# Attention key tile: the third score matmul is moved between the maxima, the fourth behind them

## The chip, the cores and the metric

The kernel runs on one core of one Trainium2 chip. The metric is device time in microseconds, as the median of several runs; the core has TensorE (PE, with its weight loads as PEld), VectorE (DVE), ScalarE (ACT), GpSimd (POOL) and SyncE (SP), which run side by side and meet at semaphores. PE writes to PSUM banks, of which ACT and DVE read.

## The reference

A decoder layer over 2048 tokens of width 256. Three parts stand one after the other: a banded attention, a cross-attention of 16 heads (16 wide) over 1601 context rows, and a feed-forward block that begins with a self-attention of 16 heads over the 2048 tokens and ends with a routed expert layer. The change lies in the two softmax attentions:

```python
# cross-attention: 1601 keys
attn = jax.nn.softmax(jnp.einsum('bhqd,bhkd->bhqk', qh, kh) * scale, axis=-1)
out = jnp.einsum('bhqk,bhkd->bhqd', attn, vh)
# self-attention of the feed-forward block: 2048 keys
scores = jnp.einsum('bqhd,bkhd->bhqk', q, k) * scale
probs = jax.nn.softmax(scores, axis=-1)
attn = jnp.einsum('bhqk,bkhd->bqhd', probs, v).reshape(B, T, D_MODEL)
```

## The kernel before

Both attentions are made by one piece of code, the class Attention and its three writers, one each for PE, ACT and DVE. Queries are taken in 4 groups of 512, heads in 4 sets of four, so an attention has 16 steps (group g, head set h). In a step the keys are gone through in tiles of 128: 13 key tiles in cross-attention, 16 in self-attention. The order of PE is written out by hand in `step`, and each engine executes its own instructions in the order written; before an instruction the code puts waits on semaphores.

What PE does in a key tile:

- **Scores** (L639): four matmuls, one for each head, keys by 512 queries, into three PSUM banks in turn. Head 0 and 2 use rows 0 to 63 of the array (j = 0), head 1 and 3 rows 64 to 127 (j = 1). Score k waits for the exponential (L729, ACT) of score k-3, which frees its bank (L636).
- **Maxima** (L626): for a later pair of heads the maximum over all keys of each query is needed ahead of time. Such a matmul gives 128 queries by a quarter of the keys (401 columns in cross-attention, 512 in self-attention), and DVE reduces it (L747). They too have three banks in turn: each waits for the reduction of the maximum three before it (L624). They alternate between array rows 0 to 47 (j = 0) and 64 to 111 (j = 1). A step has 64 of them: four in each key tile of self-attention, five in those of cross-attention but for the first, which has four. The last step of each attention has none left to do. In self-attention the last maximum of a key tile always has j = 1; in cross-attention it has j = 0 in tiles 1, 3, 5, 7, 9 and 11, and j = 1 in tiles 2, 4, 6, 8, 10 and 12.
- **Sums** (L649): probabilities times values of the key tile before, for four heads, each on its own 32 columns of the array, in fp32 (two passes each). They wait for all four exponentials of that earlier tile.
- In some tiles a **build** behind the sums (L612: queries turned for a coming job; tiles 1, 5, 7, 12 in cross-attention, 1, 6, 8, 14 in self-attention), read out by ACT (L712), or the turning of the sums (L657; tile 2).

ACT makes the four exponentials of a key tile in order of the heads. DVE reduces the maxima in order.

Of the kernel before, what the change touches and what calls it, by code (L numbers as in the profile page):

```python
# [5 lines left out]
def decoder_layer_kernel(nc, io, out):  # L6
# [25 lines left out]
    with ctx:  # L32
# [97 lines left out]
        def some(t, least=1):  # L130

            return not isinstance(t, int) or t >= least
# [441 lines left out]
        def max_bank_of(r, u, j):  # L574
            return max_bank[(2 * UNITS * r + 2 * u + j) % 3]

        def build_count(kind, n):

            if isinstance(n, int) and (kind, n) in (("qa", 0), ("qb", JOBS - 1)):
                return 1 if n == 0 else 2 * JOBS  # L580
            return 2 * n if kind == "qa" else 2 * n + 3

        def exists(n):
            return not isinstance(n, int) or n < JOBS

        def steps(eng, step):


            step(0, 0)
            with eng.Fori(0, NG - 1) as g:  # L590
                for h in range(1, 4):
                    step(g, h)
                step(g + 1, 0)
            for h in range(1, 4):
                last = step(NG - 1, h)
            return last

        def before(g, h):

            return (g, h - 1) if h else None if isinstance(g, int) and g == 0 else (g - 1, 3)  # L600
# [3 lines left out]
        def attention_tensor(pe, at):  # L604
            z = at.s

            def build(kind, g, r):
                n, pair, tile0 = 8 * g + r, r % 8, 4 * g + 4 * (r // 8)
                if kind == "qb":
                    pe.wait_ge(z["job"], n + 1)  # L610
                for q in range(GRP):
                    last = pe.matmul(misc[:, q * P:(q + 1) * P], q_op[:, tile0 + q, pair * P:(pair + 1) * P], ident16[:, :],  # L612
                                     start=True, stop=True)
                last.then_inc(z["q_ps"], 1)

            def maxima(g, r, u, j):
                n, pair, (k0, width) = 8 * g + r, r % 8, at.chunks[u % 4]
                if u == 0 and j == 0:
                    pe.wait_ge(z["q_op"], build_count("qa", n))
                before = 2 * (UNITS * n + u) + j - 2  # L620
                if (r, u, j) == (2, AHEAD // 2, 0):
                    before = before + 2
                if some(before):
                    pe.wait_ge(z["max"], before)  # L624
                rows = slice(SLOT * j, SLOT * j + MROW)
                pe.matmul(max_bank_of(r, u, j)[:, 0:width], q_max[rows, r % 2, (u // 4) * P:(u // 4 + 1) * P],  # L626
                          k_op[rows, pair, k0:k0 + width], start=True, stop=True,
                          tile_position=(SLOT * j, 0)).then_inc(z["max_ps"], 1)

            def scores(g, h, kt, head):  # L630
                m, k = at.tiles[kt][1], at.unit_at(h, kt, head)
                pair, j = head // 2, head % 2
                if kt == 0 and j == 0:
                    pe.wait_ge(z["q_op"], build_count("qb", 8 * g + 2 * h + pair))
                if k >= 3:
                    pe.wait_ge(z["exp"], 4 * at.n * 4 * g + k - 2)  # L636
                elif k == 0 and before(g, h):
                    pe.wait_ge(z["exp"], 4 * at.n * 4 * g)
                pe.matmul(score_bank[k % 3][0:m, :], k_op[SLOT * j:SLOT * (j + 1), 2 * h + pair, kt * P:kt * P + m],  # L639
                          q_exp[SLOT * j:SLOT * (j + 1), h % 2, pair, :],  # L640
                          start=True, stop=True, tile_position=(SLOT * j, 0)).then_inc(z["score"], 1)

            def sums(g, h, kt):
                m, it = at.tiles[kt][1], 4 * g + h
                pe.wait_ge(z["exp"], 4 * (at.n * it + kt + 1))
                if kt == 0 and before(g, h):
                    pe.wait_ge(z["o_sb"], it)
                for head in range(4):
                    last = pe.matmul(o_bank[32 * head:32 * head + 32, :], v_aug[0:m, kt, 4 * h + head, :],  # L649
                                     prob[0:m, at.unit_at(h, kt, head) % 8, :],  # L650
                                     start=kt == 0, stop=kt == at.n - 1, tile_position=(0, 32 * head))
                last.then_inc(z["pv"], 1)

            def turn_sums(g, h):
                pe.wait_ge(z["o_sb"], 4 * g + h + 1)
                for q in range(GRP):
                    last = pe.transpose(misc[:, q * P:(q + 1) * P], o_sb[:, q * P:(q + 1) * P], ident[:, :])  # L657
                last.then_inc(z["oT"], 1)

            for i, (kind, r) in enumerate(FIRST_BUILDS):  # L660
                if i:
                    pe.wait_ge(z["q_op"], i)
                build(kind, 0, r)
                if i in (1, 3):
                    for u in range(0 if i == 1 else 2, UNITS):
                        for j in range(2):
                            maxima(0, i // 2, u, j)
                    for u in range(2 if i == 1 else AHEAD // 2):
                        for j in range(2):
                            maxima(0, i // 2 + 1, u, j)  # L670
            pe.wait_ge(z["q_op"], len(FIRST_BUILDS))

            def step(g, h):
                it, last_step = 4 * g + h, before(g, h)
                free = (z["q_op"], build_count("qb", 8 * g + 2 * h + 1))
                for kt, m in at.tiles:


                    todo = [[m for m in at.maxima_at(h, kt, head) if exists(8 * g + m[0])] for head in range(4)]
                    for pair in range(2):  # L680
                        scores(g, h, kt, 2 * pair)
                        scores(g, h, kt, 2 * pair + 1)
                        for r, u, j in todo[2 * pair] + todo[2 * pair + 1]:
                            maxima(g, r, u, j)
                    if kt:
                        sums(g, h, kt - 1)
                    elif last_step:
                        sums(*last_step, at.n - 1)
                    if kt in at.builds_at(h):
                        kind, r = at.builds_at(h)[kt]  # L690
                        if exists(8 * g + r):
                            pe.wait_ge(*free)
                            build(kind, g, r)
                            free = (z["q_op"], build_count(kind, 8 * g + r))
                    if kt == 2 and last_step:
                        pe.wait_ge(*free)
                        turn_sums(*last_step)
                        free = (z["out"], it + 1)
                return free

            free = steps(pe, step)
            sums(NG - 1, 3, at.n - 1)
            pe.wait_ge(*free)
            turn_sums(NG - 1, 3)
# [642 lines left out]
```

## Time and profile before

| | us |
|---|---|
| median of 3 runs | 1984.55 (1983.95 to 1996.08) |
| the profiled execution's own time | 1989.2 |
| its span, first to last instruction | 1987.5 |
| PE busy in the span | 1696.3 |
| DVE busy | 1475.8 |
| ACT busy | 1241.1 |

The profiled execution is 4.65 us above the median, and 1.7 us of its time lie outside its span. The mean granted clock of TensorE in it is 0.936 of full speed. A row of matmuls in the timeline begins at its first matmul; "x2" are two that follow each other closely, and a matmul's row is longer than the distance at which the next can follow, as matmuls are pipelined.

### The profile page before, as it was taken

To read this page: it belongs to the slowest core of one execution; us is meant where nothing else is said; L and a number is where in the kernel's file an instruction comes from. 1 tells how busy PE (TensorE), PEld (TensorE's weight loads), DVE (VectorE), ACT (ScalarE), POOL (GpSimd) and SP (SyncE) were. 2 spreads that over 40 slices of the span, in tenths; PEclk is the share of its full clock that TensorE was granted. 3 is DMA by queue.
4 is the path that set the end of the run, shared out by engine and by line. 5 is a ranking of instruction groups with operands and counts; after the bars stand their busy time and mean duration, and the time that the engine had idled before them with its cause. 6 is when DMAs were issued, how large, how long until landed. Compare 5 with 4: busy or idle time off the path is not lost.

```text
span 1987.5 us, 36246 instructions
## 1 busy us (share of the span) xinstructions
PE 1696.3 (85%) x10557; PEld 669.5 (34%) x10557; DVE 1475.8 (74%) x3018; ACT 1241.1 (62%) x2530; POOL 141.7 (7%) x183
## 2 busy tenths in 40 slices
PE   7998888888888888878698888888888888875997
PEld 6752222222222222225312222222222222223896
DVE  5788788868868888516688888888888888625454
ACT  1151677767766777644317777777777777762664
POOL 2100000000000000013300000000000000012343
PEclk9995899989989999869859999999999999995999
DMA  5000000000000000000100000000000000033111
GB/s 144 6 28 1 1 1 1 1 2 2 1 3 1 1 2 1 1 0 1 42 0 1 1 1 1 2 1 1 1 2 1 1 1 1 1 116 115 46 53 38
DMA packets 25813, 31.22 MB, mean 16 GB/s; under 512 B 6556, under 2 KB 22494, under 8 KB 25630
## 3 DMA queue, kind: packets, MB, share of 16 engines
q1 hardware_dynamic: 22894, 21.85, 3.7%
q0 software_dynamic: 2736, 7.08, 1.2%
q8 instruction: 97, 1.59, 0.3%
q14 instruction: 86, 0.70, 0.1%
HBM read 22.63 MB, written 6.68 MB: 15 GB/s over the span
## 4 chain that ended last, share of the span: by engine, by line
PE 66%; ACT 14%; DVE 12%; issue 6%; ACTq 1%; DMA 0%; DVEq 0%; POOL 0%; SPq 0%; POOLq 0%
PE bank L649 24%; PE s_pair L639 16%; ACT p_arena L729 12%; DVE neg_max L747 6%; PE bank L626 6%; PE s_pair L1023 4%; PE bank L1041 3%; PE s_pair L626 3%; PE bank L612 2%; PE s_pair L186 2%; PE bank L657 1%; PE bank L176 1%; PE s_pair L816 1%; PE s_pair L360 1%; DVE q_arena L456 1%
## 5 line engine op out<-in xcount | busy, mean ns | idle before, releaser
L729 ACT ACTIVATE p_arena<-s_pair 128x512 f32<-128x512 f32 (+1 forms) x1856 | 957.7, 604 | 269.8 <-PE s_pair L639 269.7
L747 DVE TENSOR_REDUCE neg_max<-bank 128x1 f32<-128x512 f32 (+2 forms) x1360 | 808.0, 625 | 131.5 <-PE bank L626 89.6
L639 PE MATMUL s_pair<-q_exp,k_op 64*128 64x512 f16 (+1 forms) x1856 | 543.2, 394 | 178.9 <-ACT p_arena L729 157.0
L649 PE MATMUL bank<-p_arena,v_aug 128*32 128x512 f32 (+1 forms) x3712 | 507.9, 620 | 0.1
L747 DVE TENSOR_REDUCE neg_max<-s_pair 128x1 f32<-128x512 f32 (+2 forms) x688 | 429.8, 625 | 70.5 <-PE bank L626 46.5
L626 PE MATMUL bank<-k_op,q_max 48*128 48x512 f16 (+2 forms) x1360 | 426.5, 377 | 5.8 <-DVE neg_max L747 0.8
L639 PEld LDWEIGHTS s_pair<-q_exp,k_op 64*128 64x128 f16 (+1 forms) x1856 | 132.9, 94 | 741.6 <-ACT p_arena L729 638.1
L626 PE MATMUL s_pair<-k_op,q_max 48*128 48x512 f16 (+2 forms) x688 | 259.3, 377 | 3.8 <-DVE neg_max L747 1.4
L626 PEld LDWEIGHTS bank<-k_op,q_max 48*128 48x128 f16 x1360 | 116.7, 95 | 102.3 <-DVE neg_max L747 84.5
L712 ACT ACTIVATE q_exp<-bank 128x512 f16<-128x512 f32 x64 | 38.2, 597 | 121.3 <-PE bank L612 121.3
L649 PEld LDWEIGHTS bank<-p_arena,v_aug 128*32 128x32 f32 (+1 forms) x3712 | 73.7, 109 | 102.7 <-ACT p_arena L729 66.2
L758 DVE RECIPROCAL rden<-bank 128x16 f32<-128x16 f32 x32 | 8.2, 258 | 106.6 <-PE bank L657 106.6
L626 PEld LDWEIGHTS s_pair<-k_op,q_max 48*128 48x128 f16 x688 | 65.4, 95 | 54.3 <-DVE neg_max L747 46.0
L1023 PE MATMUL s_pair<-q_arena 128*128 128x128 f32 x608 | 73.3, 280 | 3.4 <-ACT q_arena L1064 2.9
L1023 PEld LDWEIGHTS s_pair<-q_arena 128*128 128x128 f32 x608 | 72.8, 197 | 4.9 <-issue 3.1
L1041 PE MATMUL bank<-q_arena 128*128 128x256 f32 x304 | 68.8, 379 | 2.4 <-issue 2.4
L712 ACT ACTIVATE q_max<-bank 128x512 f16<-128x512 f32 x64 | 38.2, 597 | 49.8 <-PE bank L612 49.8
L612 PEld LDWEIGHTS bank<-ident,q_arena 128*128 (+1 forms) x512 | 30.6, 101 | 111.2 <-issue 105.3
L798 POOL COPY p_arena<-attn_tok 128x256 f32 (+1 forms) x16 | 7.7, 484 | 793.4 <-DVE attn_tok L760 791.7
L1041 PEld LDWEIGHTS bank<-q_arena 128*128 128x128 f32 x304 | 56.3, 190 | 9.6 <-issue 2.8
L612 PE MATMUL bank<-ident,q_arena 128*128 128x128 f16 x512 | 53.7, 231 | 5.5 <-ACT q_max L712 1.4
L1260 POOL MEMSET q_arena<- 128x256 f16 x1 | 1.2, 1236 | 776.5 <-DVE attn_tok L760 776.5
(183 smaller groups left out, 1242.4 us busy)
## 6 DMA issues: line engine op xcount, KB each, us to landing
k_op<-in_L_ffn_W SPq DMA_DIRECT2D x1, 4096.0 KB, 13.0
v_aug<-in_L_ffn_W SPq DMA_DIRECT2D x1, 4096.0 KB, 24.6
res_rows<-x_sb SPq DMA_DIRECT2D x1, 2048.0 KB, 7.5
x_rows<-src_sb SPq DMA_DIRECT2D x4, 512.0 KB, 5.3
x_sb<-in_x SPq DMA_DIRECT2D x1, 1536.0 KB, 10.6
p_arena<-in_ctx SPq DMA_DIRECT2D x12, 128.0 KB, 2.0
q_arena<-in_L_attn_W_qkv SPq DMA_DIRECT2D x1, 768.0 KB, 5.4
x_sb<-in_x SPq DMA_DIRECT2D x1, 512.0 KB, 3.8
```

The source lines that it names most:

```text
L176: last = pe.matmul(bank(6)[:, part * P:(part + 1) * P], band_qk[:, keys, KC + k, :], band_qk[:, q, k, :], start=k == 0, stop=k == KC - 1)
L186: pe.matmul(bank(2 + q)[:, f * P:(f + 1) * P], w_band[:, k, f * P:(f + 1) * P], xT[:, q, k, :], start=k == 0, stop=k == KC - 1)
L360: last = pe.matmul(bank(1)[:, 0:C], aT[:, (r - 1) % 2, k, :], st.front[:, k, :], start=k == 0, stop=k == KC - 1)
L612: last = pe.matmul(misc[:, q * P:(q + 1) * P], q_op[:, tile0 + q, pair * P:(pair + 1) * P], ident16[:, :], start=True, stop=True)
L626: pe.matmul(max_bank_of(r, u, j)[:, 0:width], q_max[rows, r % 2, (u // 4) * P:(u // 4 + 1) * P], k_op[rows, pair, k0:k0 + width], start=Tr ...
L639: pe.matmul(score_bank[k % 3][0:m, :], k_op[SLOT * j:SLOT * (j + 1), 2 * h + pair, kt * P:kt * P + m], q_exp[SLOT * j:SLOT * (j + 1), h % ...
L649: last = pe.matmul(o_bank[32 * head:32 * head + 32, :], v_aug[0:m, kt, 4 * h + head, :], prob[0:m, at.unit_at(h, kt, head) % 8, :], start= ...
L712: act.activation(dest, misc, ACT.Copy).then_inc(z["q_op"], 1)
L729: act.activation(prob[0:m, k % 8, :], score_bank[k % 3][0:m, :], ACT.Exp, scale=SCALE).then_inc(z["exp"], 1)
L747: dve.tensor_reduce(neg_max[:, r % 2, u // 4, j, u % 4:u % 4 + 1], max_bank_of(r, u, j)[:, 0:width], AX.X, ALU.max, negate=True).then_inc( ...
L1023: last = pe.matmul(bank(2 * q + c // 4)[:, (c % 4) * P:(c % 4 + 1) * P], w1_use[:, k, c * P:(c + 1) * P], xsT[:, q, k, :], start=k == 0, s ...
L1041: last = pe.matmul(bank(5 + q)[:, 0:C], hidden[:, q, c, :], w2_use[:, c, :], start=c == 0, stop=c == FC - 1)
```

## The change

In a key tile PE issued two scores, the first half of the maxima, two scores, the other half of the maxima, then the sums. It now issues two scores, the first half of the maxima, the third score, the other half of the maxima, the fourth score, then the sums. Which maxima belong to which half, all banks, all waits and all counts stay. The order of DVE, ACT, POOL and SP is the same as before.

```diff
--- before.py
+++ after.py
@@ -677,11 +677,11 @@
 
 
                     todo = [[m for m in at.maxima_at(h, kt, head) if exists(8 * g + m[0])] for head in range(4)]
-                    for pair in range(2):
-                        scores(g, h, kt, 2 * pair)
-                        scores(g, h, kt, 2 * pair + 1)
-                        for r, u, j in todo[2 * pair] + todo[2 * pair + 1]:
-                            maxima(g, r, u, j)
+                    for head in range(4):
+                        scores(g, h, kt, head)
+                        if head in (1, 2):
+                            for r, u, j in todo[2 * head - 2] + todo[2 * head - 1]:
+                                maxima(g, r, u, j)
                     if kt:
                         sums(g, h, kt - 1)
                     elif last_step:
```

PE, self-attention, first step, key tile 8, before. `s_pair0` holds score banks 0 and 1, `s_pair1` score bank 2 and a bank of the maxima, `bank4` and `bank5` the other maxima, `bank6` the sums:

```order
L639 MATMUL s_pair1<-q_exp,k_op 128x512 [waits selfa_exp]
L639 MATMUL s_pair0<-q_exp,k_op 128x512 [waits selfa_exp]
L626 MATMUL bank5<-k_op,q_max 128x512 [waits selfa_max]
L626 MATMUL s_pair1<-k_op,q_max 128x512 [waits selfa_max]
L639 MATMUL s_pair0<-q_exp,k_op 128x512 [waits selfa_exp]
L639 MATMUL s_pair1<-q_exp,k_op 128x512 [waits selfa_exp]
L626 MATMUL bank4<-k_op,q_max 128x512 [waits selfa_max]
L626 MATMUL bank5<-k_op,q_max 128x512 [waits selfa_max]
L649 MATMUL bank6<-p_arena,v_aug 32x512 [waits selfa_exp]
L649 MATMUL bank6<-p_arena,v_aug 32x512 x3
```

and now:

```order
L639 MATMUL s_pair1<-q_exp,k_op 128x512 [waits selfa_exp]
L639 MATMUL s_pair0<-q_exp,k_op 128x512 [waits selfa_exp]
L626 MATMUL bank5<-k_op,q_max 128x512 [waits selfa_max]
L626 MATMUL s_pair1<-k_op,q_max 128x512 [waits selfa_max]
L639 MATMUL s_pair0<-q_exp,k_op 128x512 [waits selfa_exp]
L626 MATMUL bank4<-k_op,q_max 128x512 [waits selfa_max]
L626 MATMUL bank5<-k_op,q_max 128x512 [waits selfa_max]
L639 MATMUL s_pair1<-q_exp,k_op 128x512 [waits selfa_exp]
L649 MATMUL bank6<-p_arena,v_aug 32x512 [waits selfa_exp]
L649 MATMUL bank6<-p_arena,v_aug 32x512 x3
```

The second score of the second pair has moved behind the last two maxima, and is now the last matmul ahead of the sums.

PE, cross-attention, first step, key tile 7, which has two maxima in the first half and three in the second, before:

```order
L639 MATMUL s_pair0<-q_exp,k_op 128x512
L639 MATMUL s_pair1<-q_exp,k_op 128x512
L626 MATMUL bank4<-k_op,q_max 128x401
L626 MATMUL bank5<-k_op,q_max 128x401
L639 MATMUL s_pair0<-q_exp,k_op 128x512 x2
L626 MATMUL s_pair1<-k_op,q_max 128x401
L626 MATMUL bank4<-k_op,q_max 128x401
L626 MATMUL bank5<-k_op,q_max 128x398
L649 MATMUL bank6<-p_arena,v_aug 32x512 x4
```

and now:

```order
L639 MATMUL s_pair0<-q_exp,k_op 128x512
L639 MATMUL s_pair1<-q_exp,k_op 128x512
L626 MATMUL bank4<-k_op,q_max 128x401
L626 MATMUL bank5<-k_op,q_max 128x401
L639 MATMUL s_pair0<-q_exp,k_op 128x512
L626 MATMUL s_pair1<-k_op,q_max 128x401
L626 MATMUL bank4<-k_op,q_max 128x401
L626 MATMUL bank5<-k_op,q_max 128x398
L639 MATMUL s_pair0<-q_exp,k_op 128x512
L649 MATMUL bank6<-p_arena,v_aug 32x512 x4
```

The fourth score has moved past three maxima here.

## Rows read from the trace of the kernel before

**Rows 1.** The page: busy time, share of the span and instructions of each engine.
```profile
PE 1696.3 (85%) x10557; PEld 669.5 (34%) x10557; DVE 1475.8 (74%) x3018; ACT 1241.1 (62%) x2530; POOL 141.7 (7%) x183
```

**Rows 2.** The page: the chain that ended last, by line.
```profile
PE bank L649 24%; PE s_pair L639 16%; ACT p_arena L729 12%; DVE neg_max L747 6%; PE bank L626 6%; PE s_pair L1023 4%; PE bank L1041 3%; PE s_pair L626 3%; PE bank L612 2%; PE s_pair L186 2%; PE bank L657 1%; PE bank L176 1%; PE s_pair L816 1%; PE s_pair L360 1%; DVE q_arena L456 1%
```

**Rows 3.** Who waited for whom: engine, line, releaser, us, times, longest.
```profile
PE s_pair L639 <- ACT p_arena L729: 157.0, 433, 0.7
...
PEld bank L626 <- DVE neg_max L747: 84.5, 246, 0.7
```

**Rows 4.** Timeline, one plain key tile of self-attention: start, us, engine, line, operation.
```profile
1206.48 0.39 PE L639 MATMUL s_pair<-q_exp,k_op 64*128 64x512 f16 x2
...
1206.71 0.38 PE L626 MATMUL s_pair<-k_op,q_max 48*128 48x512 f16 x1
...
1206.93 0.38 PE L639 MATMUL s_pair<-q_exp,k_op 64*128 64x512 f16 x1
1206.98 2.07 ACT L729 ACTIVATE p_arena<-s_pair 128x512 f32<-128x512 f32 x4 [0.64 <-PE s_pair L639]
1207.12 0.69 DVE L747 TENSOR_REDUCE neg_max<-s_pair 128x1 f32<-128x512 f32 x1 [0.23 <-PE bank L626]
...
1207.63 0.39 PE L639 MATMUL s_pair<-q_exp,k_op 64*128 64x512 f16 x1 [0.33 <-ACT p_arena L729]
...
1207.73 0.38 PE L626 MATMUL bank<-k_op,q_max 48*128 48x512 f16 x1
...
1207.87 0.39 PE L626 MATMUL s_pair<-k_op,q_max 48*128 48x512 f16 x1
...
1208.19 1.07 PE L649 MATMUL bank<-p_arena,v_aug 128*32 128x512 f32 x8
...
1209.18 0.39 PE L639 MATMUL s_pair<-q_exp,k_op 64*128 64x512 f16 x2
```

**Rows 5.** Timeline, self-attention, a key tile that follows a build.
```profile
1223.79 0.39 PE L639 MATMUL s_pair<-q_exp,k_op 64*128 64x512 f16 x2
...
1225.03 0.39 PE L639 MATMUL s_pair<-q_exp,k_op 64*128 64x512 f16 x1 [0.42 <-ACT p_arena L729]
...
1225.57 1.07 PE L649 MATMUL bank<-p_arena,v_aug 128*32 128x512 f32 x8
```

**Rows 6.** Timeline, PE and DVE apart, key tile 7 of a cross-attention step.
```profile
308.02 0.39 PE L639 MATMUL s_pair<-q_exp,k_op 64*128 64x512 f16 x2
...
309.18 0.39 PE L639 MATMUL s_pair<-q_exp,k_op 64*128 64x512 f16 x1 [0.38 <-ACT p_arena L729]
...
309.73 0.34 PE L626 MATMUL bank<-k_op,q_max 48*128 48x398 f16 x1
310.00 1.07 PE L649 MATMUL bank<-p_arena,v_aug 128*32 128x512 f32 x8
311.00 0.40 PE L612 MATMUL bank<-ident,q_arena 128*128 128x128 f16 x4
```

**Rows 7.** Timeline of DVE in that key tile of cross-attention.
```profile
308.62 0.58 DVE L747 TENSOR_REDUCE neg_max<-s_pair 128x1 f32<-128x401 f32 x1 [0.48 <-PE bank L626]
309.11 1.11 DVE L747 TENSOR_REDUCE neg_max<-bank 128x1 f32<-128x401 f32 x2
```

**Rows 8.** Timeline of PE, self-attention's last step, which has no maxima.
```profile
1747.57 0.60 PE L639 MATMUL s_pair<-q_exp,k_op 64*128 64x512 f16 x3
...
1748.96 1.06 PE L649 MATMUL bank<-p_arena,v_aug 128*32 128x512 f32 x8
1749.95 0.39 PE L639 MATMUL s_pair<-q_exp,k_op 64*128 64x512 f16 x2
```

**Rows 9.** One stretch: us, busy of PE to POOL, granted clock, DMA share, GB/s.
```profile
833.00:864.00 31.00, 28.49 (x103) 4.13 (x100) 0.68 (x2) 16.93 (x34) 0.00 (x0) 0.51 0.00 1
```

**Rows 10.** The chain in order of time, cross-attention's last step.
```profile
846.65 1.86 PE bank L649 x8
...
850.35 0.99 PE bank L649
```

## Prediction

> **What bounds the kernel now.** First the page's busy times: PE 1696.3 us, DVE 1475.8, ACT 1241.1 of a span of 1987.5 [rows 1]. No engine is full, so the time is a chain that passes from one to another. The chain that ended last, by line, says where: sums (L649) 24%, scores (L639) 16%, exponentials (L729) 12%, reductions (L747) 6%, maxima (L626) 6% and 3% [rows 2]. Then who waited for whom: scores on PE wait for exponentials, 157.0 us in 433 times, and maxima for reductions, 84.5 us in 246 for one group [rows 3]. So both attentions are bound by a loop that closes once in a key tile, and the timeline of one tile must tell which wait in it ends last.
>
> I call the scores s0 to s3, the sums V, and in self-attention the four maxima mA to mD. Times count from s0. In a plain tile of self-attention [rows 4] s0 and s1 start at 0, mA and mB at 0.23, s2 at 0.45. ACT begins at 0.50, and its first exponential (0.60, as s3 shows by starting right behind it) lets s3 start at 1.15. DVE begins on mA at 0.64 and takes 0.69, so it ends at 1.33. That bank is the one mD needs, and mD starts at 1.39. V starts at 1.71 and the next s0 at 2.70. Two paths thus meet at mD, 0.01 to 0.02 apart: over ACT (s3 at 1.15, mC 0.10 later, mD 0.14 behind it) and over DVE (1.33 and some 0.06 for the semaphore). From mD on all is PE: 0.32 to V, 0.99 to the next s0.
>
> In cross-attention a tile has five maxima, and the last, mE, waits for the reduction of the second. There the paths lie far apart [rows 6, 7]: s3 starts at 1.16, but the second reduction starts at 1.09 and takes about 0.58 (the first one's length), to 1.67 or so, and mE starts at 1.71, V at 1.98, what follows V at 2.98. DVE alone sets this loop.
>
> Where ACT has read a build first, its exponentials come 0.10 late. Such a tile in self-attention has s3 at 1.24 and V at 1.78 [rows 5]: there ACT's path is later than DVE's.
>
> **The change part by part.** Nothing is added or removed, and no other engine's order moves. Only s3 moves, from ahead of the last two or three maxima to behind them.
>
> What it takes off the path: mC and mD no longer queue behind s3, so the wait for the first exponential does not hold them. In a plain tile of self-attention that gains nothing, since mD still needs the bank that DVE frees at 1.33. mC moves up, to 0.67 (behind s2 in the same half of the rows, 0.22 as from mA to s2 [rows 4]), but DVE reduces in order, and two reductions of up to 0.69 each keep it from 0.64 until 1.9 or so, so this too gains nothing. In cross-attention mE stays at 1.71 for the same reason. The wait of s3 for its exponential is then over when s3's turn comes, and costs nothing.
>
> What it puts on the path: s3 now stands between the last maximum and V. What that costs depends on the half of the array's rows. Two matmuls in one half follow at 0.22 for 512 columns (mA to s2 [rows 4]), which is 0.17 for 401 columns by proportion. In the other half the next may overlap; the nearest row is mC behind s3, which had itself just waited: 0.10 [rows 4]. From a last matmul of 512 columns to V it is 0.32 (mD to V [rows 4]), from one of about 400 it is 0.27 [rows 6].
>
> - Self-attention, plain tile: mD at 1.39, s3 at 1.61, V at 1.93 where it was 1.71. That is 0.21 to 0.22; I take 0.21. There are 11 such tiles in a step.
> - Self-attention, the 5 tiles in a step in which V stood at about 1.78 [rows 5] (tiles 1, 2, 7, 9 and 15, each next to one where ACT also read a build or the sums): V goes to 1.92 as well, so 0.14. The gain on ACT's path is real here, 0.07, and taken off in this number.
> - Cross-attention, six tiles in which the last maximum has j = 1, as s3 has: 0.17 + 0.32 in place of 0.27, so 0.22.
> - Cross-attention, six tiles in which it has j = 0: 0.10 + 0.32 in place of 0.27, so 0.15.
> - Cross-attention, tile 0 has four short maxima, and its last waits only for the first reduction (0.60 and 0.58, so 1.18 [rows 7]), about when s3 had its turn (1.16). Here ACT's path set V, gain and loss about cancel, and I take 0.
>
> Each delay of V passes on whole: the next s0, or the build, starts 0.99 to 1.00 behind V [rows 4, 6, 8], and ACT and DVE have idle time ahead of each tile (0.64 and 0.23 us in the tile of rows 4). A fourth exponential that starts later, by about 0.15, ends at 2.7, ahead of the next s0 at 2.92, and its first reader comes later still. DVE's order stays, and its fourth reduction ends by 3.40 at the latest (four of 0.69 from 0.64), 0.48 us into the next tile, where mC asks for that bank at 0.67.
>
> The last step of each attention has no maxima and keeps its order: a tile there takes 2.38 us from s0 to s0 [rows 8], before as after. So 15 steps of 16 count, twice.
>
> Sum: self-attention 15 x (11 x 0.21 + 5 x 0.14) = 15 x 3.01 = 45 us; cross-attention 15 x (6 x 0.22 + 6 x 0.15) = 15 x 2.22 = 33 us; together 78 us. The profiled execution would go from 1989.2 to 2067; it lies 4.65 us above the median, and so the median goes from 1984.55 to **2063 us**, 4% slower.
>
> The step from mE to s3 in the other half has a rule against it. The Trainium skill, "TensorE: Matmul & The Clock Gate", section "The mechanism" of its part on row and column tiling, says that matmuls in different row groups start some 4 ns apart. The trace agrees where both stand ready (s0 and s1 are one row "x2" of 0.39 us, as wide as a single matmul [rows 4]), but not behind a wait, where 0.10 us lie between s3 and mC. By the page the six tiles would cost 0.05 in place of 0.15, an estimate of 9 us less in all, 2054.
>
> **The rivals.**
>
> *Cheap step (inside the range).* After the wait for DVE, s3 in the same half could follow mD at 0.10 and not at 0.22, if what counts is the issue and not the columns. Then a self-attention tile costs 0.10 and 0.03, a cross-attention tile 0.15: 15 x (1.1 + 0.15 + 1.8) = 46 us, 2030. Against it: mA to s2 is 0.22 in each tile.
>
> *No cost.* s3 is hidden beside the last maximum as s1 is beside s0: self-attention 0, cross-attention 0.05 for the wider last matmul, 15 x 12 x 0.05 = 9 us, 1994. For it: the pairs "x2" [rows 4]. Against it: such a pair is one of each half, while mD and s3 have j = 1 both.
>
> *Faster.* If the first exponential and not DVE is what holds mD, then the change sets maxima free. Its bound is a tile without any: V at 1.39 [rows 8], and with mD out of the way early, s3 at 1.15 and V at 1.47. Against 1.71 that is 0.24 in 15 x 16 tiles, 58 us, so 1927. It decides by which of the two paths into mD ends last; the rows have them 0.01 to 0.02 apart, so the measured tile doesn't refute it alone. What does is DVE's end at 1.33: mD cannot start before it, whatever ACT does. A gain needs DVE to end earlier, and its start at 0.64 hangs on mA, which does not move.
>
> *The clock falls.* A tile that is 7% longer with the same work leaves PE idler. PE's granted clock is 0.51 for 31 us in cross-attention's last step [rows 9], where PE has no maxima to fill it; there a V takes 1.86 us and a tile 3.70 [rows 10], against 0.99 and 2.38 at full clock [rows 8]. Ahead of that fall PE had done such thin tiles. If each of the 16 steps of cross-attention got 14 more us at the lower level, 1.2 GHz, that is some 4 tiles each at 0.87 for V alone: 16 x 4 x 0.87 = 56 us on top, 2119. Against it: the plain tiles of self-attention's last step are as thin and run at full clock [rows 8].
>
> The same page's section "A second HAM failure mode: psum-queue depth-cycling" says that short idle times between groups of matmuls can make the clock swing between its levels; the trace agrees in so far as it has that one stretch at 0.51, and by that rule the time would be this rival's.
>
> **How the numbers follow.** Forecast with its own small variants, 2045 to 2085: 0.70. Cheap step: 0.12. Clock: 0.08. No cost: 0.05. Faster: 0.05. The range from 2027 to 2100 holds the first two whole, and what of the clock rival is partial. About 1% is what a measurement of this kernel can tell from no change (20 us). Faster by over 1%: 0.05. Within 1%: 0.05. Slower by over 1%: 0.90.
>
> **What the profile after would show.** In a plain tile of self-attention s0 to s0 at 2.92 in place of 2.70, with mC near 0.67, mD unchanged at 1.39, s3 0.22 behind it, V 0.32 behind that. In cross-attention mE unchanged at 1.71 and what follows V at 3.13 to 3.20. The wait of scores for exponentials falls from 157.0 us to near nothing; that of maxima for reductions grows. Busy times of DVE and ACT stay at 1476 and 1241, and the last step keeps 2.38. The prediction is wrong if mD starts before 1.39, if s3 starts less than 0.2 us behind mD, or if V no longer stands 0.32 behind the last score. It also fails if the stretches of low clock become more.

## The result, and the profile after

The changed kernel takes 2066.04 us (median of 4 runs, 2054.95 to 2071.76) against 1984.25 us for the kernel before (4 runs). The ratio is 1.0394, 95% interval 1.0333 to 1.0454: 4% slower. Its profiled execution took 2071.76 us, with a span of 2070.0 us and a mean granted clock of 0.932.

The page's busy times and the chain by line, which answer to [rows 1, 2]:

```profile
PE 1757.1 (85%) x10557; PEld 668.5 (32%) x10557; DVE 1470.2 (71%) x3018; ACT 1273.1 (62%) x2530; POOL 141.0 (7%) x183
...
PE bank L649 23%; DVE neg_max L747 17%; PE s_pair L639 12%; PE bank L626 9%; PE s_pair L626 4%; PE s_pair L1023 3%; PE bank L1041 3%; PE bank L612 2%; PE s_pair L186 1%; ACT p_arena L729 1%; PE s_pair L816 1%; PE bank L657 1%; PE bank L176 1%; PE s_pair L360 1%; DVE q_arena L456 1%
```

PE is busy for 61 us more without one matmul more, as the last maxima and s3 overlap less (with the halves swapped, below, they overlap again and PE is busy for 1672.4 us). DVE is as busy as before (1470.2 against 1475.8 us). In the chain the exponentials (L729) have gone from 12% to 1%, and the reductions (L747) have come from 6% to 17%.

Who waited for whom, which answers to [rows 3]:

```profile
PEld bank L626 <- DVE neg_max L747: 315.9, 485, 1.1
...
PE s_pair L639 <- ACT p_arena L729: 13.8, 32, 0.7
```

Scores on PE waited 157.0 us for exponentials before and wait 13.8 now; one group of maxima waited 84.5 us for reductions and waits 315.9 now.

A plain key tile of self-attention (key tile 4 of the fifth step), in order of time, which answers to [rows 4]:

```profile
1273.69 0.39 PE L639 MATMUL s_pair<-q_exp,k_op 64*128 64x512 f16 x2
...
1274.19 2.13 ACT L729 ACTIVATE p_arena<-s_pair 128x512 f32<-128x512 f32 x4 [0.80 <-PE s_pair L639]
1274.33 1.29 DVE L747 TENSOR_REDUCE neg_max<-bank 128x1 f32<-128x512 f32 x2 [0.44 <-PE bank L626]
1274.36 0.38 PE L626 MATMUL s_pair<-k_op,q_max 48*128 48x512 f16 x1
...
1275.08 0.39 PE L626 MATMUL bank<-k_op,q_max 48*128 48x512 f16 x1 [0.35 <-DVE neg_max L747]
1275.16 0.09 PEld L639 LDWEIGHTS s_pair<-q_exp,k_op 64*128 64x128 f16 x1
1275.31 0.38 PE L639 MATMUL s_pair<-q_exp,k_op 64*128 64x512 f16 x1
...
1275.61 1.07 PE L649 MATMUL bank<-p_arena,v_aug 128*32 128x512 f32 x8
...
1276.61 0.39 PE L639 MATMUL s_pair<-q_exp,k_op 64*128 64x512 f16 x2
```

Counted from s0: mC at 0.67, mD at 1.39, s3 at 1.62, the sums at 1.92, the next s0 at 2.92. The exponentials are one row of 2.13 us instead of 2.07, since the fourth now waits for its score. The chain that ended last, in the same tile, tells why mD stands where it stood:

```profile
1274.34 0.69 DVE neg_max L747
1275.03 0.05 issue
1275.08 0.39 PE bank L626
```

It goes over the reduction (0.69), the 0.05 us between its end and mD, and mD, and from there over s3 and the sums. Before, the same view of the tile of [rows 4] went over the first exponential and s3; that path ended 0.01 to 0.02 us behind the one over the reduction:

```profile
1206.98 0.61 ACT p_arena L729
...
1207.63 0.39 PE s_pair L639
```

A tile of self-attention with a build, PE alone. Like all of self-attention's tiles but the one behind the turning of the sums (tile 3, 2.12), it has its sums at 1.92; in a tile of the kind of [rows 5] they stood at 1.78:

```profile
1285.71 0.39 PE L639 MATMUL s_pair<-q_exp,k_op 64*128 64x512 f16 x2
...
1287.63 1.06 PE L649 MATMUL bank<-p_arena,v_aug 128*32 128x512 f32 x8
```

Cross-attention, key tile 7 (the last maximum, inside the row "x2", uses rows 0 to 47 and s3 the other half), PE and its weight loads, which answers to [rows 6]:

```profile
398.05 0.39 PE L639 MATMUL s_pair<-q_exp,k_op 64*128 64x512 f16 x2
...
399.28 0.82 PE L626 MATMUL bank<-k_op,q_max 48*128 48x401 f16 x2 [0.28 <-DVE neg_max L747]
...
399.76 0.09 PEld L626 LDWEIGHTS bank<-k_op,q_max 48*128 48x128 f16 x1 [0.39 <-DVE neg_max L747]
399.84 0.09 PEld L639 LDWEIGHTS s_pair<-q_exp,k_op 64*128 64x128 f16 x1
399.85 0.38 PE L639 MATMUL s_pair<-q_exp,k_op 64*128 64x512 f16 x1
400.16 1.06 PE L649 MATMUL bank<-p_arena,v_aug 128*32 128x512 f32 x8
...
401.16 0.40 PE L612 MATMUL bank<-ident,q_arena 128*128 128x128 f16 x4
```

The last maximum is released at 1.71, as before; the fourth score starts at 1.80 and the sums at 2.11 instead of 1.98; what follows stands at 3.11 instead of 2.98. In key tile 4 of the same step both are in the upper half; the row 389.93 is the weight load of the last maximum, and DVE's row begins 0.37 us behind the first maximum (388.45):

```profile
388.22 0.39 PE L639 MATMUL s_pair<-q_exp,k_op 64*128 64x512 f16 x2
...
388.45 0.34 PE L626 MATMUL bank<-k_op,q_max 48*128 48x401 f16 x2
...
388.82 1.06 DVE L747 TENSOR_REDUCE neg_max<-bank 128x1 f32<-128x401 f32 x2 [0.60 <-PE bank L626]
...
389.93 0.09 PEld L626 LDWEIGHTS bank<-k_op,q_max 48*128 48x128 f16 x1 [0.39 <-DVE neg_max L747]
...
390.12 0.38 PE L639 MATMUL s_pair<-q_exp,k_op 64*128 64x512 f16 x1
...
390.42 1.07 PE L649 MATMUL bank<-p_arena,v_aug 128*32 128x512 f32 x8
```

There the last maximum is released at 1.71 as before, s3 starts at 1.90, the sums at 2.20, the next tile at 3.20.

### The profile page after: what moved, and what is told of

It reads as the page before. It is cut to its first block, busy times and chain, and to the rows that moved or that the text cites. A ratio compares the mean times of both kernels' runs of the same rounds, so it can differ in the third digit from the quotient of the medians.

```text
span 2070.0 us, 36246 instructions
## 1 busy us (share of the span) xinstructions
PE 1757.1 (85%) x10557; PEld 668.5 (32%) x10557; DVE 1470.2 (71%) x3018; ACT 1273.1 (62%) x2530; POOL 141.0 (7%) x183
## 4 chain that ended last, share of the span: by engine, by line
PE 66%; DVE 23%; issue 6%; ACT 3%; DVEq 1%; DMA 0%; POOL 0%; SPq 0%; POOLq 0%; ACTq 0%
PE bank L649 23%; DVE neg_max L747 17%; PE s_pair L639 12%; PE bank L626 9%; PE s_pair L626 4%; PE s_pair L1023 3%; PE bank L1041 3%; PE bank L612 2%; PE s_pair L186 1%; ACT p_arena L729 1%; PE s_pair L816 1%; PE bank L657 1%; PE bank L176 1%; PE s_pair L360 1%; DVE q_arena L456 1%
## 5 line engine op out<-in xcount | busy, mean ns | idle before, releaser
L729 ACT ACTIVATE p_arena<-s_pair 128x512 f32<-128x512 f32 (+1 forms) x1856 | 989.2, 601 | 315.7 <-PE s_pair L639 298.7
L747 DVE TENSOR_REDUCE neg_max<-bank 128x1 f32<-128x512 f32 (+2 forms) x1360 | 804.6, 624 | 180.3 <-PE bank L626 117.1
L626 PE MATMUL bank<-k_op,q_max 48*128 48x512 f16 (+2 forms) x1360 | 447.7, 378 | 115.8 <-DVE neg_max L747 99.0
L747 DVE TENSOR_REDUCE neg_max<-s_pair 128x1 f32<-128x512 f32 (+2 forms) x688 | 429.1, 624 | 98.0 <-PE bank L626 70.3
L626 PEld LDWEIGHTS bank<-k_op,q_max 48*128 48x128 f16 x1360 | 117.3, 96 | 345.6 <-DVE neg_max L747 315.9
```

The source lines that it names most:

```text
L729: act.activation(prob[0:m, k % 8, :], score_bank[k % 3][0:m, :], ACT.Exp, scale=SCALE).then_inc(z["exp"], 1)
L747: dve.tensor_reduce(neg_max[:, r % 2, u // 4, j, u % 4:u % 4 + 1], max_bank_of(r, u, j)[:, 0:width], AX.X, ALU.max, negate=True).then_inc( ...
```

## Experiments

All times are medians of 4 executions or more, and each ratio is to the kernel before timed on the same chip. The experiments ran on two chips, where the kernel before took 1984.75 us (self-attention alone, the swapped halves, the short reductions) and 1985.15 us (the others). A "plain tile" is a self-attention tile without a build, with none ahead of it.

### The new order in one attention alone

This edit is shown against the kernel before; "..." marks lines left out of a fence.

```diff
-                    for pair in range(2):
-                        ...
+                    late = at.n == 16          # second kernel: at.n == 13
+                    for head in range(4):
+                        scores(g, h, kt, head)
+                        if head in ((1, 2) if late else (1, 3)):
+                            half = 0 if head == 1 else 2
+                            for r, u, j in todo[half] + todo[half + 1]:
+                                maxima(g, r, u, j)
```

Self-attention alone. Expected:

> The new order in self-attention alone, cross-attention as before. The theory (the fourth score stands behind the last maximum, which DVE releases at 1.39 us in the tile, and delays the sums): 11 tiles of a step by 0.21 and 5 by 0.14 us, 15 steps, so 45 us over the kernel before, about 2029 us; a plain tile 2.92 us, cross-attention tiles as before (2.98). Rival (the loss is mostly in more time at the low clock, which falls in cross-attention): well under 45 us, 1995 to 2010.

Measured: 2034.9 us, ratio 1.0235 (1.0172 to 1.0299), so 47 us (34 to 59), where 45 was expected. Plain tiles are 2.92, cross-attention tiles 2.98.

Cross-attention alone. Expected:

> The new order in cross-attention alone, self-attention as before. The theory: 33 us by the sum on record, 31 with the 0.08 us that the changed kernel shows behind a maximum of the other half (six tiles by 0.22 and six by 0.13, 15 steps), so about 2016 us. With self-attention alone at 45 to 50 us the two add up to the whole change. Rival (the two halves of the change are not independent, one makes the clock fall in the other): 20 us away from that.

Measured: 2023.92 us, ratio 1.0178 (1.0111 to 1.0245). By the ratio that is 35 us (22 to 49), in line with the 31 to 33 expected. The two add to 4.1% where the whole change has 3.9%, so no effect of one half of the change on the other shows; the intervals leave room for one of some 20 us.

### The halves of the maxima swapped

```diff
-                rows = slice(SLOT * j, SLOT * j + MROW)
+                w = 1 - j
+                rows = slice(SLOT * w, SLOT * w + MROW)
-                          tile_position=(SLOT * j, 0)).then_inc(z["max_ps"], 1)
+                          tile_position=(SLOT * w, 0)).then_inc(z["max_ps"], 1)
-                dve.tensor_reduce(neg_max[:, r % 2, u // 4, j, u % 4:u % 4 + 1], ...
+                dve.tensor_reduce(neg_max[:, r % 2, u // 4, 1 - j, u % 4:u % 4 + 1], ...
```

This is on top of the changed kernel. The last line keeps each reduced maximum in the place of its head, as the other rows hold the other head. Expected:

> The changed kernel with the maxima's halves of the array's rows swapped, so that in each self-attention tile the last maximum uses rows 0 to 47 and the fourth score rows 64 to 127; in cross-attention six tiles of a step gain that and six lose it. The theory (the price of the step is the columns of a matmul in the same half, 0.22 us; in the other half the score follows after 0.08 us, as in the changed kernel's cross-attention): sums at 1.79 instead of 1.92 us in a plain self-attention tile, 13 to 14 hundredths in 240 tiles, so 32 us less than the changed kernel, about 2034 us; cross-attention the same. Rival (what counts is the place in the issue order, whatever the half): 2066 us, the fourth score still 0.22 us behind the last maximum.

Measured: 2040.96 us, ratio to the kernel before 1.025 (1.0178 to 1.0321), which lies below the changed kernel's interval (1.0333 to 1.0454). By the medians that is 25 us less than the changed kernel, of 32 expected. Its lines are shifted by one (L640 scores, L627 maxima, L650 sums). PE in a plain tile:

```profile
1418.90 0.39 PE L640 MATMUL s_pair<-q_exp,k_op 64*128 64x512 f16 x2
...
1420.29 0.39 PE L627 MATMUL bank<-k_op,q_max 48*128 48x512 f16 x1 [0.57 <-DVE neg_max L748]
1420.37 0.38 PE L640 MATMUL s_pair<-q_exp,k_op 64*128 64x512 f16 x1
1420.69 1.06 PE L650 MATMUL bank<-p_arena,v_aug 128*32 128x512 f32 x8
```

The last maximum is at 1.39 as ever, s3 now 0.08 behind it instead of 0.23, the sums at 1.79, the next tile at 2.78. The order of issue is the changed kernel's, and only the half has changed: 0.14 of the 0.22 us that the tile had become longer is the wait of s3 for a matmul in its own half. The part that remains, 0.08, is what the place behind the last maximum costs in either half. Tile by tile at full clock, self-attention is 32 us shorter than in the changed kernel, as expected, and cross-attention the same within 1 us. From the first score to the last it is 35 us shorter in the one and 6 us longer in the other, where this execution has 89 us at 1.2 GHz against 71.

### Short reductions, under both orders

```diff
-                dve.tensor_reduce(neg_max[...], max_bank_of(r, u, j)[:, 0:width], AX.X, ALU.max,
+                dve.tensor_reduce(neg_max[...], max_bank_of(r, u, j)[:, 0:128], AX.X, ALU.max,
```

Both kernels leave out of each maximum the columns from 128 on. The order before. Expected:

> The kernel before, with each reduction of a maximum reading 128 columns instead of 401 or 512: the part left out is the rest of the keys in the maxima; all matmuls stay. DVE's reduction then takes some 0.3 us instead of 0.57 to 0.69. The theory: in a self-attention tile the path over ACT (fourth score at 1.15, last maximum 0.24 behind) takes over where DVE's ended, so 2.68 to 2.70 us, nearly as before; in cross-attention the last maximum moves from 1.71 to about 1.50 us, so 180 tiles lose 0.2 us; together about 1940 us. Rival (DVE does not hold the last maximum): 1980 us or more.

The changed order. Expected:

> The changed kernel with the same reductions of 128 columns (the rest of the keys is left out of the maxima). The theory says that the sign turns: the last maximum is released near 1.0 us in a self-attention tile, the fourth score stands at 1.22, the sums at 1.54 instead of 1.70, so 0.15 us less in 240 tiles than the kernel before with the same reductions; in cross-attention the sums at 1.60 to 1.70 instead of 1.77; together some 55 to 60 us faster than that kernel, about 1885 us. Rival (the new order costs 0.2 us a tile by its place alone, whenever DVE is done): 70 to 80 us slower than that kernel, about 2020 us.

Measured: 1897.76 us (ratio 0.9551, 0.9472 to 0.9629) and 1826.98 us (0.9197, 0.9138 to 0.9257). The two intervals lie apart, and the changed order is now the faster one by 71 us, where I expected 55 to 60. Both kernels are faster than expected in all, by 42 and 58 us. Of that, 31 us are work that the sum had left out: the maxima that are made ahead of each attention's first step wait for their reductions too (12 us less in the profiles ahead of cross-attention, 19 ahead of self-attention). Another 9 or so, in the order before, are key tile 3 of each step, whose reductions come late behind the result of the step before: it went from 3.21 to 2.65 us in cross-attention and from 2.90 to 2.69 in self-attention, where the sum had 0.2 and next to nothing. In the changed order the sums of cross-attention came at 1.54 to 1.63, earlier than the 1.60 to 1.70 expected. What is left, some us, is not isolated. The order before, a plain tile:

```profile
1282.94 0.39 PE L639 MATMUL s_pair<-q_exp,k_op 64*128 64x512 f16 x2
...
1283.58 0.29 DVE L747 TENSOR_REDUCE neg_max<-bank 128x1 f32<-128x128 f32 x1 [1.17 <-PE s_pair L626]
...
1284.09 0.39 PE L639 MATMUL s_pair<-q_exp,k_op 64*128 64x512 f16 x1 [0.33 <-ACT p_arena L729]
...
1285.62 0.39 PE L639 MATMUL s_pair<-q_exp,k_op 64*128 64x512 f16 x2
```

The first reduction takes 0.29 us instead of 0.69 now, but the tile still takes 2.68, since s3 waits for the exponential until 1.15 and the maxima stand behind it (mD at 1.38). The changed order:

```profile
1235.68 0.39 PE L639 MATMUL s_pair<-q_exp,k_op 64*128 64x512 f16 x2
...
1236.67 0.09 PEld L626 LDWEIGHTS bank<-k_op,q_max 48*128 48x128 f16 x1 [0.45 <-DVE neg_max L747]
...
1236.90 0.38 PE L639 MATMUL s_pair<-q_exp,k_op 64*128 64x512 f16 x1
...
1237.20 1.06 PE L649 MATMUL bank<-p_arena,v_aug 128*32 128x512 f32 x8
...
1238.20 0.39 PE L639 MATMUL s_pair<-q_exp,k_op 64*128 64x512 f16 x2
```

The weight load of the last maximum stands at 0.99, s3 at 1.22, the sums at 1.52, the next s0 at 2.52. So the new order does free the maxima from the exponential: with short reductions the tile gains 0.16 us by it, although s3 stands 0.23 behind the last maximum here too. With full reductions DVE holds the last maximum until 1.39 all the same. The sign of the change hangs on which of the two is late.

### The fourth score ahead of the last maximum

`first` and `second` are the two halves of a tile's maxima.

```diff
+                    scores(g, h, kt, 2)
+                    for r, u, j in second[:-1]:
+                        maxima(g, r, u, j)
+                    scores(g, h, kt, 3)
+                    for r, u, j in second[-1:]:
+                        maxima(g, r, u, j)
```

Expected:

> The fourth score only moved ahead of the last maximum of the tile, so behind one maximum of the second half (two in the cross-attention tiles that have three there) and no longer directly ahead of the sums. The theory (it costs only what stands behind the last maximum, since DVE releases that one): in a plain self-attention tile the fourth score at 1.15, the last maximum at 1.39, the sums at 1.71 us, a tile of 2.70; cross-attention tiles 2.98; together the time of the kernel before, 1984 us within 10. Rival (each maximum that the fourth score is moved past costs its share): about half of the loss or more, 2025 us.

Measured: 1979.2 us (median of 10), ratio 0.9976 (0.9938 to 1.0014): no difference from the kernel before, and tile by tile both attentions sum to the same within 0.3 us. PE in a plain tile:

```profile
1368.50 0.39 PE L639 MATMUL s_pair<-q_exp,k_op 64*128 64x512 f16 x2
...
1369.65 0.39 PE L639 MATMUL s_pair<-q_exp,k_op 64*128 64x512 f16 x1
1369.89 0.39 PE L626 MATMUL bank<-k_op,q_max 48*128 48x512 f16 x1
1370.21 1.07 PE L649 MATMUL bank<-p_arena,v_aug 128*32 128x512 f32 x8
1371.21 0.39 PE L639 MATMUL s_pair<-q_exp,k_op 64*128 64x512 f16 x2
```

Here mC stands at 0.67, as in the changed kernel, s3 at 1.15, mD at 1.39, the sums at 1.71, the next tile at 2.71. Moving the fourth score past a maximum costs nothing here as long as DVE's release is still to come; the whole loss belongs to its last step, past the maximum that DVE holds.

### The first maximum beside the first score

```diff
+                    scores(g, h, kt, 0)
+                    if first and first[0][2] == 0:
+                        maxima(g, *first.pop(0))
+                    scores(g, h, kt, 1)
+                    for r, u, j in first:
+                        maxima(g, r, u, j)
+                    ...
```

with the fourth score as in the experiment above and the halves swapped. If DVE's path binds, it must help to start it earlier. The swap was not run by itself in this order. Expected:

> The fourth score ahead of the last maximum, the maxima's halves swapped, and the first maximum of a tile, where it then uses rows 64 to 111 (all self-attention tiles, six of the later twelve in cross-attention), issued between the first and the second score, beside the first. The theory (the path over DVE begins at the first maximum): DVE starts at 0.41 instead of 0.64 us, releases the last maximum at 1.16, so that in self-attention the fourth score at 1.15 binds and the sums start at 1.55 to 1.60 instead of 1.71; in the six cross-attention tiles the sums at 1.75 instead of 1.98; 240 x 0.13 + 90 x 0.22 = 51 us faster than the kernel before, about 1933 us. Rival (DVE's path is not what binds, or the second score's delay is): no gain, 1984 us or more.

Measured: 1947.55 us, ratio 0.982 (0.9755 to 0.9885), 37 us faster than the kernel before, of 51 expected. The mechanism held and a size was off: DVE starts at 0.46, not at 0.41 (self-attention) or 0.37 (cross-attention), so the six cross-attention tiles gained 0.14 instead of 0.22, which is 7 of the 14 us. Self-attention's tiles gained 29 us of 31 in sum. The rest goes along with a lower granted clock, 0.927 to 0.938 in these executions against a median of 0.941 in those of the kernel before, and was not isolated.

The last kernel chooses the half for each pair of maxima:

```diff
+                starts = [AHEAD + 2 * 2 * UNITS * i // self.n for i in range(self.n)]
+                self.kept = {(i // (2 * UNITS) % 2, i // 2 % UNITS) for i in starts if i % 2}
+...
+            def half_of(self, r, u, j):
+                return j if (r % 2, u) in self.kept else 1 - j
```

Expected:

> As the kernel with the first maximum beside the first score, but with the halves chosen for each pair of maxima, so that the first maximum of every tile has the other half than the first score. The theory: the other six cross-attention tiles of a step gain 0.22 us too, 20 us more, about 1913 us. Rival: the same time as with half of the tiles, 1933 us.

Measured: 1927.39 us, ratio 0.9714 (0.966 to 0.9767), faster than both kernels: 58 us below the kernel before. The step of 20 us from the kernel above is the one expected; the 14 us above the expected 1913 are those by which that kernel had missed. A plain tile (L646 scores, L633 maxima, L656 sums):

```profile
1323.24 0.39 PE L646 MATMUL s_pair<-q_exp,k_op 64*128 64x512 f16 x1
1323.25 0.39 PE L633 MATMUL bank<-k_op,q_max 48*128 48x512 f16 x1
...
1324.40 0.39 PE L646 MATMUL s_pair<-q_exp,k_op 64*128 64x512 f16 x1 [0.32 <-ACT p_arena L744]
...
1324.48 0.38 PE L633 MATMUL bank<-k_op,q_max 48*128 48x512 f16 x1
...
1324.80 1.06 PE L656 MATMUL bank<-p_arena,v_aug 128*32 128x512 f32 x8
```

The first maximum starts with s0, 0.01 behind it. Now s3 at 1.16 is the later path, the last maximum stands 0.08 behind it, the sums at 1.56, the next tile at 2.55. In cross-attention, key tile 4 (s0 at 500.31); the rows are the first maximum, the first reductions, the last maximum and the sums:

```profile
500.32 0.34 PE L633 MATMUL bank<-k_op,q_max 48*128 48x401 f16 x1
...
500.77 1.06 DVE L762 TENSOR_REDUCE neg_max<-bank 128x1 f32<-128x401 f32 x2 [0.34 <-PE bank L633]
...
501.89 0.34 PE L633 MATMUL bank<-k_op,q_max 48*128 48x398 f16 x1
...
502.16 1.06 PE L656 MATMUL bank<-p_arena,v_aug 128*32 128x512 f32 x8
```

DVE starts at 0.46 instead of 0.60, the last maximum stands at 1.58 instead of 1.71, the sums at 1.85, the next tile at 2.84 instead of 2.98. DVE still sets this loop.

## Why the prediction was right

**What binds.** The two paths into the last maximum, over ACT and over DVE, were read off the timeline of the kernel before, and the step that mattered was that mD cannot start before DVE's reduction of mA has ended, whatever ACT does. mD stayed at 1.39 and mE at 1.71 to the hundredth. The short reductions show it directly: shorten DVE's path, and the same change gains 71 us. They also confirm how near the two paths were: over ACT alone mD stands at 1.38.

**The price of s3 behind it.** Self-attention: 0.22 us in the plain tile (2.70 to 2.92), where 0.21 to 0.22 was forecast: s3 is 0.23 behind mD and the sums 0.31 behind s3. The sums stand at 1.92 in the tiles behind a build too, so 0.14 there, as forecast. The row that gave it, s2 behind mA in the same half, was the right one, and the swapped halves confirm it. The count of tiles was off: before, the sums stood at 1.78 and 1.76 in tiles 6 and 14 as well, and at 1.81 in tile 1. In tiles 6 and 14 it was DVE that came late (it starts at 0.71 and 0.70 instead of 0.64, behind a reduction that gathers the finished maxima); in the longer tiles after, it no longer does. So nine tiles of a step lost 0.22 and seven lost 0.12 to 0.17, against eleven by 0.21 and five by 0.14 in the sum. The slightly higher price and the smaller count nearly cancel, which is luck.

**Cross-attention.** 0.22 where both are in one half, as forecast. In the other half s3 starts 0.08 behind mE and not 0.10, so 0.13 instead of 0.15: a size, 2 us in all. The 4 ns that the Trainium skill gives for matmuls in different row groups ("TensorE: Matmul & The Clock Gate", section "The mechanism") would have made it 0.05, by the estimate on record. Behind a wait the changed kernel has 0.08 and the one with swapped halves too, so for this place the measurement decides against that figure. The first tile of a step hardly moved (2.73 to 2.72).

**The sum.** 78 us on record. From the two traces, tile by tile with medians over the steps at full clock, it is 45 in self-attention (45 forecast) and 31 in cross-attention (33), 75 together (44.6 and 30.6). From the first score to the last, the attentions are 46 and 31 us longer. The medians of the runs differ by 82, the spans of the profiles by 82.5; one attention alone measured 47 and 35. The 7 us above the tiles' sum were no term of the forecast: 3 lie inside the attentions and 5 behind self-attention, in stretches at 1.2 GHz and around them.

**The clock.** The prediction named as a sign of being wrong that the stretches of low clock become more, and in a small way they did. By mean clock and span, the profiled execution spends 284 us at 1.2 GHz against 253 before; over the runs the median is 252 against 232. What such time costs can be estimated from the 20 executions of the kernel before that were timed with the experiments: the longest, 2004.3 us, has a clock of 0.926 and the shortest, 1975.87 us, one of 0.947, and over all 20 a microsecond more at 1.2 GHz goes with 0.31 us more of time. That makes 6 us of the 82 (9 in the profiles), about what the tiles leave over. So the clock rival is there at a tenth of its size; its 56 us fell, and the loss stands in tiles at full clock. Whether the new order brings the extra low clock is open, since single executions of one kernel differ by more. The trace of the kernel before also has more than the one stretch at 0.51 that the prediction gives: inside cross-attention, with maxima in the tiles, the clock is 0.51 at 410 to 424 us and 0.53 at 584 to 595 us. So it fell in tiles with maxima too.

**The other rivals.** *No cost* and *cheap step* fell with s3 at 0.23 behind mD. *Faster* fell as said, and its own mechanism is real: with short reductions the new order gains 0.16 us in a plain tile (2.68 to 2.52), where that rival had 0.24 with full ones.

## What to carry to other kernels

Before moving an instruction behind another, find out what the other waits for and which path into it ends last; here a matmul placed between the release of that wait and the end of the loop cost 0.22 us in the half of the rows in use and 0.13 in the other, and the same matmul placed ahead of the release cost nothing. Where two paths meet within hundredths of a microsecond, a reorder that shortens one gains next to nothing, and it must not lengthen what comes behind both. The gain here lay at the other end of the same path: the first maximum, issued beside the first score in the other half of the array's rows, starts DVE earlier, and the kernel with it in every tile takes 3% less time.

## What the runs showed of the hardware

A matmul in the other half of the rows that is queued behind one that has just been released starts 0.08 us behind it (swapped halves, and cross-attention of the changed kernel), though two that both stand ready start within 0.01 us. The weight loads already stand 0.08 us apart there (399.76 and 399.84), and they do so behind mD in the same half too (mD at 1275.08 and the load for s3 at 1275.16), where the matmul then starts only at 0.23. From the start of the last 512-column matmul to the sums it is 0.31 to 0.32 us in every kernel and order, by medians over the tiles. In cross-attention DVE begins its reduction 0.45 us after a first maximum that starts beside the first score (500.32 to 500.77), against 0.37 us after one that starts in the next pair (388.45 to 388.82). In self-attention it is 0.45 to 0.46 against 0.41 to 0.42. Why, the runs don't show.
